# First cross attention of a six-layer decoder: row maxima turned by themselves and added to the turned scores by a product of 8 rows

## The chip, the cores and the metric

The kernel runs as one program on one core of a Trainium2 chip. The metric is device time in microseconds (us) from start to end of one execution. The engines are TensorE (PE in the rows, PEld its weight loads), VectorE (DVE), ScalarE (ACT), GpSimd (POOL) and SyncE (SP), which starts DMAs. Each engine works through its own instructions in the order in which they are written, and engines wait for each other by semaphores.

## The reference

Six layers follow each other on x of 8 sequences of 256 tokens with 512 channels, each with a residual sum and a layer norm behind it. The change lies in the second of them, the cross attention to ctx (8 x 256 tokens of 256 channels) with 32 heads of 16 channels:

```python
q = (x @ Wq).reshape(b, n, N_HEADS, HEAD_DIM)
k, v = jnp.split(ctx @ Wkv, 2, axis=-1)
...
q = apply_axial_rope(q, pos_map)
k = apply_axial_rope(k, ctx_pos_map)
scale = 1.0 / np.sqrt(HEAD_DIM).astype(np.float32)
logits = jnp.einsum('bqhd,bkhd->bhqk', q, k) * scale
w = jax.nn.softmax(logits, axis=-1)
attn = jnp.einsum('bhqk,bkhd->bqhd', w, v)
...
x = _layernorm(x + attn @ Wout + bout)
```

The fourth layer is a causal self attention with 16 heads; the same function of the kernel builds it.

## The kernel before

`small_attention` (L964) builds both layers: `xattn0` calls it with 32 heads, not causal (tiles named c_...), `attn1` with 16 heads, causal (tiles named a_...). For every sequence b it projects x and ctx, turns the rows of q and k by the rotary tables, splits each number into a high and a low float16 part, and writes them into `q_stack` and `k_stack`: four slots of 16 channels for a head. Slots 0 to 2 hold the high and low parts, so that one product over the slots gives the score in more than float16. PE turns the stacks (L1205) into `qS` and `kS`, where channels lie on partitions.

Each head has its scores computed twice. `scores` (L1247, two products of 128 x 256 into a bank of `psS`) has queries on partitions, and DVE takes each query's maximum from it (`rowmax`, L1421, into `peak`). `scores_turned` (L1266, two products of 128 x 256 into a bank of `psT`) has keys on partitions, which the product with v needs. There the maximum must be taken off along the free axis, and slot 3 does that: `k_stack` holds the constant 1024 in the first channel of slot 3, and once the maxima of a group of 8 heads are known, DVE writes -maximum/1024 into the first channel of slot 3 of `q_stack` (`fill_slots`, L1428). PE then turns these 8 heads' stacks a second time (`turn_peaks`, L1215, 8 transposes), and ACT moves the result over `qS` (L1391, 128 x 1024). ACT then takes the exponential (`expo`, L1337) and its high part (L1094), POOL the low part (`low_p`, L1144), and PE multiplies by v (`pv`, L117 to L119, 12 products of 17 columns). POOL clears the first channel of slot 3 for each new q (L1138).

The order of work is a table by hand. One step t is one head: PE issues `scores`, `scores_turned`, `pv` and then the pieces that the table gives for slot t mod 32 (projections, transposes of x, of stacks "sk", of maxima "peak", of the output "o", output projection "y"). The other engines loop over the same t and treat a piece one step later. A batch's 32 heads are one round of 32 slots; the maxima of groups are turned in slots 29, 5, 13 and 21. The pieces share two banks `psP` in turn, so a piece waits until the one before the last has been moved out. `scores_turned` waits at the first head of each group until the group's maxima are in place.

```python
def scores_turned(b, h):
    ...
    for m in range(NT):
        out = S[:, m * N:m * N + N - q0]
        last = pe.matmul(out, kS[:, b % 2, k_of(h), m * P:(m + 1) * P], qS[:, b % 2, h // HB, q0:N],
                         start=True, stop=not causal, skip_group_check=True)
```

Of the kernel before, what the change touches and what calls it, by code (L numbers as in the profile page):

```python
# [16 lines left out]
P = 128  # L17
# [946 lines left out]
def small_attention(nc, G, W, tag, H, D, KVH, causal, from_ctx, bias_dram, at, w, low, fed=None):  # L964
# [16 lines left out]
    KH = H if HB > 1 else KVH  # L981
    with Scope(nc, tag, low) as sc:
# [13 lines left out]
        shift = sc.sb("shift", [P, 1], F32)  # L996
# [13 lines left out]
        s.slot_clear, s.stack_ready, s.inv_ready = sc.sem("slot_clear"), sc.sem("stack_ready"), sc.sem("inv_ready")  # L1010
# [45 lines left out]
        def frees_bank(kind, n):  # L1056
            if kind == "sk":
                return "act" if sk_uses[n][0] == "q" else "dve"
            return "act" if kind == "peak" else "dve"
# [42 lines left out]
        with nc.Block() as block:  # L1102
# [15 lines left out]
            def _(pool):  # L1118
                pool.memset(shift[:, :], -1.0 / SHIFT).then_inc(s.zeroed, 1)
                pool.memset(q_stack[:, :, :, :, 3, :], 0.0).then_inc(s.zeroed, 1)  # L1120
                pool.memset(k_stack[:, :, :, 3, 1:D], 0.0).then_inc(s.zeroed, 1)
                pool.memset(k_stack[:, :, :, 3, 0:1], SHIFT).then_inc(s.zeroed, 1)
# [48 lines left out]
            def _(pe):  # L1171
# [21 lines left out]
                def turn_stack(b, j):  # L1193
                    kind, n, b0, nb = sk_uses[j]
                    if from_ctx:
                        pe.wait_ge(s.stack_ready, unit(b, kind, n) + 1)
                        if kind == "q":
                            pe.wait_ge(s.slot_clear, NT * b + n + 1)
# [57 lines left out]
                def scores_turned(b, h):  # L1256
# [6 lines left out]
                    for m in range(NT):  # L1263
# [28 lines left out]
                for t in range(FIRST, LAST):  # L1292
# [6 lines left out]
                    for kind, b, n in pieces_at(t):  # L1299
# [3 lines left out]
                        if kind == "sk" and b == 0 and n == 0:  # L1303
                            pe.wait_ge(s.zeroed, 8 if HB > 1 else 6)
# [4 lines left out]
                        elif kind == "peak":  # L1309
                            turn_peaks(b, n)  # L1310
# [20 lines left out]
            def _(act):  # L1331
# [7 lines left out]
                def q_stack_is_free(b):  # L1339
                    if b >= 2:  # L1340
                        act.wait_ge(s.bank_ready, use["peak", b - 2, NG - 1] + 1)
# [17 lines left out]
                for t in range(FIRST, LAST):  # L1359
                    if own_pieces(t):  # L1360
                        own.high(act, own_pieces(t))
                    for kind, b, n in pieces_at(t - 1):
                        rows = slice(n * P, (n + 1) * P)
                        turned_stack = kind == "sk" and frees_bank(kind, n) == "act"
                        if kind in ("x", "o", "v", "kv", "peak") or turned_stack or (kind == "q" and not from_ctx):
# [24 lines left out]
                        elif kind == "peak":  # L1390
# [18 lines left out]
            def _(dve):  # L1409
# [7 lines left out]
                def rowmax(b, h):  # L1417
                    a = b * H + h
                    dve.wait_ge(s.s_ready, a + 1)
                    S = SB[a % 2][:, 0:EW].rearrange("p (r m) -> p r m", r=PIECES)  # L1420
                    dve.tensor_reduce(peak[:, h, :], S, X_AXIS, ALU.max).then_inc(s.m_done, 1)  # L1421
# [86 lines left out]

                if HB > 1:
# [3 lines left out]
                if not from_ctx:  # L1513
                    dve.wait_ge(s.zeroed, 8 if HB > 1 else 6)
                for t in range(FIRST, LAST):
                    if own_pieces(t):
                        own.low(dve, own_pieces(t))
                    for kind, b, n in pieces_at(t - 1):
# [4 lines left out]
                        elif kind == "sk" and frees_bank(kind, n) == "dve":  # L1523
                            if from_ctx and b == 0 and n == 0:
                                dve.wait_ge(s.zeroed, 8 if HB > 1 else 6)
# [3 lines left out]
                            move_stack(dve.tensor_copy, b, n).then_inc(s.bank_dve, 1)  # L1529
                        elif kind == "y":  # L1530
                            measure(b, n)
                    if (found := peak_head(t)) is not None:
                        b, h = found
                        rowmax(b, h)
                        if h % GH == GH - 1:
# [1345 lines left out]
```

## Time and profile before

| what | us |
|---|---|
| median of 3 runs | 3251.03 |
| lowest and highest run | 3241.36, 3251.85 |
| the profiled execution | 3245.8 |
| its span, first to last instruction | 3244.0 |
| first cross attention in it, steps t = 0 to 255 | 758.98 to about 1222 |
| one round of 32 heads in it, middle of the layer | 61.44 |

The profiled execution lies 5.2 us below the median of the runs and between the lowest and the highest. In the rows, a matmul's duration reaches beyond the start of the next one, because matmuls are pipelined: how long TensorE is held by one is read from start to start. An entry "x4" merges four instructions; its time is from the start of the first to the end of the last. "128*128 128x256" is a stationary operand of 128 rows by 128 columns and a moving one of 256 columns. PEclk is the granted share of TensorE's 2.4 GHz.

### The profile page before, as it was taken

The page shows a single profiled execution, that of the slowest core. Times are in us where ns is not written, and L with a number is a line of the kernel's source. Part 1 is how long each engine was busy: PE and PEld are TensorE (multiplying, and loading weights), DVE is VectorE, ACT ScalarE, POOL GpSimd, SP SyncE. Part 2 cuts the span into 40 slices and gives each one's busy share as a digit, 9 for nine tenths or more (in the row PEclk, how much of TensorE's full clock was granted, in tenths as well). Part 3 has the DMA queues.
Part 4 walks back from the last instruction along what each step waited for, and adds up shares of the span by engine and source line. Part 5 has one row for each costly group of instructions (what it writes and reads, how often), then busy time and mean ns, then how long its engine had stood idle before and what let it go on. Part 6 is the DMA issues. An engine that isn't in the chain of part 4 may idle for free. (4 is left out here: it accounts for less than half of the span.)

```text
span 3244.0 us, 64425 instructions
## 1 busy us (share of the span) xinstructions
PE 2827.4 (87%) x24738; PEld 2004.9 (62%) x24738; DVE 2104.0 (65%) x4863; ACT 1773.2 (55%) x3844; POOL 1431.7 (44%) x1539
## 2 busy tenths in 40 slices
PE   5999999967888887999999878989999999975786
PEld 3666666635666665777777656667666676652343
DVE  6677777667777776655555557766555555555896
ACT  4555555546878884333333267755444444454885
POOL 3444444435878884544454425551111112213563
PEclk8999999988989997999999989999999999987998
DMA  5000000010000012000000011002000110022000
GB/s 174 24 1 2 1 1 1 1 43 1 2 2 2 2 47 93 27 8 8 1 1 1 1 56 34 21 2 75 24 30 31 36 40 1 1 78 72 14 20 27
DMA packets 47124, 81.75 MB, mean 25 GB/s; under 512 B 5730, under 2 KB 15972, under 8 KB 46692
## 3 DMA queue, kind: packets, MB, share of 16 engines
q1 hardware_dynamic: 46820, 77.64, 7.2%
q8 instruction: 198, 3.24, 0.4%
q14 instruction: 106, 0.87, 0.1%
HBM read 73.44 MB, written 4.19 MB: 24 GB/s over the span
## 5 line engine op out<-in xcount | busy, mean ns | idle before, releaser
L1144 POOL TENSOR_TENSOR c_pT<-c_prob,c_pT 128x512 f16<-128x512 f32 x256 | 296.2, 1172 | 100.9 <-ACT c_pT L1094 98.5
L2027 POOL TENSOR_TENSOR c_prob<-c_prob,c_inv 128x512 f32<-128x512 f32 x128 | 133.1, 1042 | 302.1 <-DVE c_inv L2245 302.1
L789 DVE SCALAR_TENSOR_TENSOR a_pT<-psT,a_kvh_t,a_pT 128x256 f16<-128x256 f32 (+1 forms) x256 | 94.6, 411 | 169.0 <-ACT a_pT L695 169.0
L1421 DVE TENSOR_REDUCE c_peak<-psS 128x2 f32<-128x512 f32 x256 | 170.7, 684 | 36.6 <-PE psS L1247 34.0
L1144 POOL TENSOR_TENSOR a_pT<-a_prob,a_pT 128x384 f16<-128x384 f32 x128 | 120.8, 950 | 157.9 <-ACT a_pT L1094 157.2
L1337 ACT ACTIVATE c_prob<-psT 128x512 f32<-128x512 f32 x256 | 154.8, 605 | 62.2 <-PE psT L1266 41.6
L1094 ACT CAST c_pT<-c_prob 128x512 f16<-128x512 f32 x256 | 158.6, 620 | 0.0
L2161 ACT ACTIVATE c_prob<-c_prob,c_negmax 128x256 f32<-128x256 f32 x256 | 127.8, 501 | 55.2 <-DVE c_negmax L2237 54.2
L488 POOL TENSOR_TENSOR a_q_rot<-a_q_cos,a_q_sin 128x512 f32<-128x512 f32 x64 | 87.9, 1373 | 155.8 <-DVE a_q_sin L808 155.8
L507 POOL TENSOR_TENSOR a_prob<-a_prob,a_inv 128x128 f32<-128x128 f32 x128 | 52.4, 410 | 220.3 <-DVE a_inv L782 220.3
L1677 POOL TENSOR_TENSOR f_ch<-f_h,f_c 128x256 f32<-128x256 f32 x88 | 76.2, 866 | 142.6 <-DVE f_h L1894 142.4
L2169 ACT CAST c_pT<-psT 128x512 f16<-128x512 f32 x128 | 74.7, 583 | 110.1 <-PE psT L2039 110.1
L1899 DVE TENSOR_TENSOR f_chs<-f_ch,f_chs 128x768 f16<-128x768 f32 x88 | 107.4, 1220 | 33.1 <-ACT f_chs L1827 32.4
L695 ACT ACTIVATE a_pT<-psT,a_kvh_t 128x256 f16<-128x256 f32 (+1 forms) x256 | 93.2, 418 | 56.3 <-PE psT L534 56.3
L2039 PE MATMUL psT<-ident,c_prob 128*128 128x128 f32 x512 | 83.0, 286 | 44.5 <-POOL c_prob L2027 44.5
L2373 POOL TENSOR_TENSOR f_hg<-f_h,f_g 128x512 f32<-128x512 f32 x64 | 81.4, 1273 | 90.1 <-DVE f_h L2579 90.1
L1247 PE MATMUL psS<-c_kS,c_qS 128*128 128x256 f16 x512 | 105.6, 292 | 16.6 <-DVE c_peak L1421 14.0
L1266 PE MATMUL psT<-c_qS,c_kS 128*128 128x256 f16 x512 | 106.7, 293 | 7.6 <-ACT c_prob L1337 7.0
L1811 ACT ACTIVATE f_sil<-psS 128x256 f32<-128x256 f32 x48 | 18.4, 383 | 171.8 <-PE psS L119 171.8
L2249 DVE TENSOR_TENSOR c_pT<-psT,c_pT 128x512 f16<-128x512 f32 x128 | 87.7, 685 | 32.0 <-ACT c_pT L2169 32.0
L1678 POOL TENSOR_TENSOR f_ch<-f_ch 128x256 f32<-128x256 f32 x88 | 104.3, 1186 | 6.9
L2237 DVE CUSTOM_DVE_ANT_0 c_prob<-psS,c_hide_rows 128x256 f32<-128x256 f32 x256 | 97.0, 418 | 15.6 <-PE psS L119 15.6
(629 smaller groups left out, 11369.4 us busy)
## 6 DMA issues: line engine op xcount, KB each, us to landing
c_feed<-in_L_ffn_w1T SPq DMA_DIRECT2D x16, 512.0 KB, 3.6
c_feed<-in_L_ffn_w2T SPq DMA_DIRECT2D x16, 512.0 KB, 3.5
x_all<-in_x SPq DMA_DIRECT2D x8, 512.0 KB, 7.3
a_ring<-in_L_attn_WqT SPq DMA_DIRECT2D x8, 512.0 KB, 5.6
a_ring<-in_L_attn_WoutT SPq DMA_DIRECT2D x8, 512.0 KB, 4.2
a_feed<-in_L_xattn_Wq SPq DMA_DIRECT2D x8, 512.0 KB, 3.7
c_feed<-in_L_xattn_Wo SPq DMA_DIRECT2D x8, 512.0 KB, 4.0
c_feed<-in_L_ffn_w3T SPq DMA_DIRECT2D x8, 512.0 KB, 3.6
```

The lines of the kernel that those rows point to most:

```text
L789: last = dve.scalar_tensor_tensor(pT[1][:, r, m, m * P:N], T[:, m * N + m * P:(m + 1) * N], kvh_t[:, b % 2, m, H + h:H + h + 1], pT[0][:, ...
L1094: copy(pT[0][:, c % NPH, :], prob[:, c % NPX, :]).then_inc(p_high(c)[0], 1)
L1144: pool.tensor_tensor(pT[1][:, c % NPH, :], prob[:, c % NPX, :], pT[0][:, c % NPH, :], ALU.subtract)\
L1247: last = pe.matmul(S[:, first:first + w], qS[:, b % 2, h // HB, n * P:(n + 1) * P], kS[:, b % 2, k_of(h), 0:w], start=True, stop=not causa ...
L1266: last = pe.matmul(out, kS[:, b % 2, k_of(h), m * P:(m + 1) * P], qS[:, b % 2, h // HB, q0:N], start=True, stop=not causal, skip_group_che ...
L1337: act.activation(prob[:, c % NPX, :], ST[c % 2][:, 0:EW], ACT.Exp).then_inc(s.e_done, 1)
L1421: dve.tensor_reduce(peak[:, h, :], S, X_AXIS, ALU.max).then_inc(s.m_done, 1)
L1678: pool.tensor_tensor(ch[:, r, 2, :], ch[:, r, 0, :], ch[:, r, 1, :], ALU.add)\
L1899: dve.tensor_tensor(chs[1][:, t % 2, :, :], ch[:, t % 2, :, :], chs[0][:, t % 2, :, :], ALU.subtract).then_inc(s.ch_lo.handle, 1)
L2027: pool.tensor_tensor(prob[:, h % NPB, :, :], prob[:, h % NPB, :, :], inv[:, h % NPB, :].rearrange("p (n a) -> p n a", a=1).broadcast_to([P ...
L2161: last = act.activation(prob[:, r, n, :], prob[:, r, n, :], ACT.Exp, scale=-1.0, bias=negmax[:, r, n:n + 1], accum_out=sums[:, r, n:n + 1])
L2237: last = dve.tensor_tensor_reduce(prob[:, r, n, :], SB[h % NS][:, n * N:(n + 1) * N], hide, 1.0, BIG, ALU.add, ALU.min, negmax[:, r, n:n + 1])
```

## The change

In the cross attention (`by_row`, not causal) slot 3 stays zero. PE turns the maxima of a group themselves: two float32 transposes of 128 x 8 (`turn_peak_rows`), which give 8 rows of 256. DVE moves them out of the bank, scaled by -1/1024, into `peak_rows` (`move_peaks`). In `scores_turned` each of the two products is followed by a further product into the same place: its stationary operand `pick` has 8 rows by 128 columns, holds 1024 in the row of the head and zero in the other seven, and is made once by DVE; its moving operand is the 8 rows of `peak_rows`. `fill_slots`, the second turning of the stacks, ACT's move over `qS` and POOL's clearing go away in this layer. In the causal layer `fill_slots` becomes one reduction and two products of 4 columns, where it was one maximum of 4 and one product of 8.

```diff
+    by_row = not causal
+        late = sc.sb("late", [P, GH], F32) if causal else None
+        peak_rows = sc.sb("peak_rows", [GH, NG, N], F16) if by_row else None
+        pick = sc.sb("pick", [GH, GH, P], F16) if by_row else None
...
-                    if kind == "q":
-                        pool.memset(q_stack[:, b % 2, n, :, 3, 0:1], 0.0).then_inc(s.slot_clear, 1)
...
+                def turn_peak_rows(b, g):
+                    pe.wait_ge(s.m_done, b * H + (g + 1) * GH)
+                    for n in range(NT):
+                        last = pe.transpose(bank_of("peak", b, g)[0:GH, n * P:(n + 1) * P],
+                                            peak[:, g * GH:(g + 1) * GH, n], G.ident[:, :])
+                    last.then_inc(s.bank_ready, 1)
...
-                                         start=True, stop=not causal, skip_group_check=True)
-                        if causal:
+                                         start=True, stop=False, skip_group_check=True)
+                        if by_row:
+                            last = pe.matmul(out, pick[:, h % GH, :], peak_rows[:, h // GH, q0:N], start=False, stop=True,
+                                             skip_group_check=True)
+                        else:
...
-                    if causal:
-                        step(dve.tensor_tensor(peak[:, heads, 1], peak[:, heads, 1], peak[:, heads, 2], ALU.max))
-                    dve.tensor_tensor(q_stack[:, b % 2, :, heads, 3, 0], peak[:, heads, 0:NT].rearrange("p h n -> p n h"),
-                                      shift[:, 0:1].rearrange("p (n h) -> p n h", n=1).broadcast_to([P, NT, GH]),
-                                      ALU.mult).then_inc(s.slot_done, 1)
+                    step(dve.tensor_reduce(late[:, :], peak[:, heads, 1:3], X_AXIS, ALU.max))
+                    slots = q_stack[:, b % 2, :, heads, 3, 0]
+                    scale = shift[:, 0:1].broadcast_to([P, GH])
+                    dve.tensor_tensor(slots[:, 0, :], peak[:, heads, 0], scale, ALU.mult)
+                    dve.tensor_tensor(slots[:, 1, :], late[:, :], scale, ALU.mult).then_inc(s.slot_done, 1)
+
+                def move_peaks(b, g):
+                    dve.wait_ge(s.bank_ready, use["peak", b, g] + 1)
+                    if b:
+                        dve.wait_ge(s.st_ready, H * (b - 1) + (g + 1) * GH)
+                    dve.tensor_scalar(peak_rows[:, g, :], bank_of("peak", b, g)[0:GH, 0:N], -1.0 / SHIFT, None, ALU.mult)\
+                        .then_inc(s.bank_dve, 1)
...
+                if by_row:
+                    dve.tensor_scalar(pick[:, :, :], G.ident_h[0:GH, 0:GH].rearrange("p (h a) -> p h a", a=1)
+                                      .broadcast_to([GH, GH, P]), SHIFT, None, ALU.mult).then_inc(s.zeroed, 1)
```

On TensorE, slot 13 of a round in the middle of the layer, before (moving operand first, then the stationary one; c_oT, c_o_rows are the output's tiles):

```order
L1222 MATMUL psP<-ident,c_o_rows 128x128 x4
L1247 MATMUL psS<-c_kS,c_qS 128x256 x2
L1266 MATMUL psT<-c_qS,c_kS 128x256 x2
L117 MATMUL psO<-c_v_ones_11216,c_pT_11223 128x17
...
L1205 MATMUL psP<-ident_h,c_q_stack 128x128 x8
L1215 MATMUL psP<-ident_h,c_q_stack 128x128 x8
```

The same place after:

```order
L1232 MATMUL psP<-ident,c_o_rows 128x128 x4
L1257 MATMUL psS<-c_kS,c_qS 128x256 x2
L1276 MATMUL psT<-c_qS,c_kS 128x256
L1279 MATMUL psT<-c_peak_rows,c_pick 128x256
L1276 MATMUL psT<-c_qS,c_kS 128x256
L1279 MATMUL psT<-c_peak_rows,c_pick 128x256
L117 MATMUL psO<-c_v_ones_11216,c_pT_11224 128x17
...
L1208 MATMUL psP<-ident_h,c_q_stack 128x128 x8
L1215 MATMUL psP<-ident,c_peak 8x128 x2
```

The two turned products of a head, which stood side by side, now alternate with the two of 8 rows, and the 8 transposes of the group have become 2.

On VectorE at the same slot and the next, before:

```order
L1327 COPY c_kS<-psP 64x8x128
L1328 COPY c_kS<-psP 64x8x128
L1421 TENSOR_REDUCE c_peak<-psS 128x2
L1428 TENSOR_TENSOR c_q_stack<-c_peak,c_shift 128x2x8
L1463 TENSOR_TENSOR c_oT_11211<-psP,c_oT_11210 128x4x128
L1421 TENSOR_REDUCE c_peak<-psS 128x2 x3
```

After:

```order
L1340 COPY c_kS<-psP 64x8x128
L1341 COPY c_kS<-psP 64x8x128
L1437 TENSOR_REDUCE c_peak<-psS 128x2
L1486 TENSOR_TENSOR c_oT_11211<-psP,c_oT_11210 128x4x128
L1437 TENSOR_REDUCE c_peak<-psS 128x2
L1452 TENSOR_SCALAR c_peak_rows<-psP 8x256
L1437 TENSOR_REDUCE c_peak<-psS 128x2 x2
```

The write into the stack ahead of the output's low part is gone, and the move of the turned maxima stands one maximum later.

## Rows read from the trace of the kernel before

**Rows 1.** Stretches: start:end, length, busy us of each engine (instructions), granted clock, DMA.

```profile
core 0: us, PE busy (x) PEld busy (x) DVE busy (x) ACT busy (x) POOL busy (x), PEclk, DMA share, GB/s
933.86:995.30 61.44, 53.49 (x698) 40.05 (x697) 47.68 (x86) 48.87 (x86) 49.74 (x47) 0.89 0.01 2
956.55:959.96 3.41, 3.21 (x34) 2.97 (x35) 3.33 (x6) 2.32 (x6) 3.41 (x5) 0.50 0.02 5
963.38:970.20 6.82, 5.29 (x51) 3.99 (x52) 4.03 (x7) 4.13 (x6) 2.96 (x3) 0.50 0.00 0
990.68:994.10 3.42, 3.42 (x41) 2.77 (x42) 1.86 (x4) 3.32 (x6) 2.34 (x3) 0.50 0.02 5
...
758.98:811.15 52.17, 43.70 (x582) 31.95 (x581) 39.26 (x70) 46.30 (x82) 42.49 (x40) 0.93 0.01 2
811.15:1179.55 368.40, 319.53 (x4178) 239.06 (x4177) 286.04 (x516) 293.85 (x518) 299.04 (x278) 0.89 0.01 2
1179.55:1222.00 42.45, 32.00 (x545) 25.08 (x544) 26.32 (x47) 36.43 (x67) 37.66 (x35) 0.97 0.27 89
```

**Rows 2.** Waits of PE in 933.86:995.30: who waited for whom, us, times, longest.

```profile
PE psP L1215 <- DVE c_oT L1463: 3.3, 1, 3.3
PE psP L1215 <- DVE c_q_stack L1428: 1.6, 3, 0.8
PE psS L1247 <- DVE c_peak L1421: 1.1, 2, 0.6
```

**Rows 3.** Timeline of PE over one step without a piece: start, us, instruction.

```profile
975.59 0.38 PE L1247 MATMUL psS<-c_kS,c_qS 128*128 128x256 f16 x2
975.81 0.38 PE L1266 MATMUL psT<-c_qS,c_kS 128*128 128x256 f16 x2
976.03 0.17 PE L117 MATMUL psO<-c_v_ones,c_pT 128*128 128x17 f16 x1
...
976.33 0.38 PE L1247 MATMUL psS<-c_kS,c_qS 128*128 128x256 f16 x2
```

**Rows 4.** Timeline of PE around products with few rows, in two other layers.

```profile
1352.83 0.17 PE L1754 MATMUL psO<-ident_h 128*128 128x8 f16 x1
1352.93 0.61 PE L1757 MATMUL psO<-f_wts,f_row_pick 2*128 2x256 f16 x4
1353.47 0.28 PE L117 MATMUL psP<-f_a_part,f_wB 128*128 128x256 f16 x1
...
110.95 0.49 PE L534 MATMUL psT<-ident,a_prob 128*128 128x128 f32 x3
111.38 0.31 PE L602 MATMUL psS<-ident,a_kvh 32*128 32x32 f32 x2
111.62 0.28 PE L117 MATMUL psO<-a_pT,a_v 128*128 128x256 f16 x1
```

**Rows 5.** Timeline of PE around two transposes with 2 stationary columns, in another layer.

```profile
1341.76 0.17 PE L1728 MATMUL psO<-ident_h 128*128 128x8 f16 x1
1341.79 0.38 PE L1730 MATMUL psO<-ident,f_top 128*2 128x128 f32 x2
1342.01 0.27 PE L117 MATMUL psS<-f_xT,f_wug 128*128 128x256 f16 x1
```

**Rows 6.** VectorE by line: durations ns least/median/most, first and last start.

```profile
L1428 DVE TENSOR_TENSOR c_q_stack<-c_peak,c_shift x32: 229/733/4248, 754.8 to 1209.1; 128x16 f16<-128x16 f32 x32
L1489 DVE TENSOR_TENSOR c_o_rows<-psO,c_inv x32: 423/424/426, 789.1 to 1227.4; 128x256 f32<-128x256 f32 x32
L1427 DVE TENSOR_TENSOR a_peak<-a_peak x32: 166/564/956, 1890.4 to 2159.9; 128x4 f32<-128x4 f32 x32
```

**Rows 7.** Timeline: one long write into the stack, what followed, the layer's start.

```profile
960.07 4.24 DVE L1428 TENSOR_TENSOR c_q_stack<-c_peak,c_shift 128x16 f16<-128x16 f32 x1
964.17 0.68 DVE L1463 TENSOR_TENSOR c_oT<-psP,c_oT 128x512 f16<-128x512 f32 x1
964.91 1.04 PE L1215 MATMUL psP<-ident_h,c_q_stack 128*128 128x128 f16 x8 [3.34 <-DVE c_oT L1463]
...
714.98 1.15 DVE L236 TENSOR_TENSOR c_wkv<-c_ring,c_wkv 128x1024 f16<-128x1024 f32 x1
```

More of the change, by code:

```diff
@@ L995, in small_attention @@
         peak = sc.sb("peak", [P, H, PIECES], F32)
-        shift = sc.sb("shift", [P, 1], F32)
+        late = sc.sb("late", [P, GH], F32) if causal else None
+        shift = None if by_row else sc.sb("shift", [P, 1], F32)
+        peak_rows = sc.sb("peak_rows", [GH, NG, N], F16) if by_row else None
+        pick = sc.sb("pick", [GH, GH, P], F16) if by_row else None
         inv = sc.sb("inv", [P, NT, GH], F32)
@@ L1009, in small_attention @@
         s.rot_parts, s.rot_ready, s.rot_hi = sc.sem("rot_parts"), sc.sem("rot_ready"), sc.sem("rot_hi")
-        s.slot_clear, s.stack_ready, s.inv_ready = sc.sem("slot_clear"), sc.sem("stack_ready"), sc.sem("inv_ready")
+        s.stack_ready, s.inv_ready = sc.sem("stack_ready"), sc.sem("inv_ready")
         s.r_biased, s.chain, s.var_ready, s.rstd_ready, s.x_done = (
@@ L1058, in frees_bank @@
                 return "act" if sk_uses[n][0] == "q" else "dve"
-            return "act" if kind == "peak" else "dve"
+            return "act" if kind == "peak" and not by_row else "dve"
         use, freed, hi_at, v_at = {}, [], {}, {}
@@ L1118, in _ @@
             def _(pool):
-                pool.memset(shift[:, :], -1.0 / SHIFT).then_inc(s.zeroed, 1)
                 pool.memset(q_stack[:, :, :, :, 3, :], 0.0).then_inc(s.zeroed, 1)
-                pool.memset(k_stack[:, :, :, 3, 1:D], 0.0).then_inc(s.zeroed, 1)
-                pool.memset(k_stack[:, :, :, 3, 0:1], SHIFT).then_inc(s.zeroed, 1)
+                if by_row:
+                    pool.memset(k_stack[:, :, :, 3, :], 0.0).then_inc(s.zeroed, 1)
+                else:
+                    pool.memset(shift[:, :], -1.0 / SHIFT).then_inc(s.zeroed, 1)
+                    pool.memset(k_stack[:, :, :, 3, 1:D], 0.0).then_inc(s.zeroed, 1)
+                    pool.memset(k_stack[:, :, :, 3, 0:1], SHIFT).then_inc(s.zeroed, 1)
                 pool.memset(v_ones[0][:, :, :, :, D:VW], 1.0).then_inc(s.zeroed, 1)
@@ L1196, in turn_stack @@
                         pe.wait_ge(s.stack_ready, unit(b, kind, n) + 1)
-                        if kind == "q":
-                            pe.wait_ge(s.slot_clear, NT * b + n + 1)
                     else:
@@ L1303, in _ @@
                         if kind == "sk" and b == 0 and n == 0:
-                            pe.wait_ge(s.zeroed, 8 if HB > 1 else 6)
+                            pe.wait_ge(s.zeroed, 7 if HB > 1 else 6)
                         if kind == "x":
@@ L1309, in _ @@
                         elif kind == "peak":
-                            turn_peaks(b, n)
+                            (turn_peak_rows if by_row else turn_peaks)(b, n)
                         elif kind == "o":
@@ L1340, in q_stack_is_free @@
                     if b >= 2:
-                        act.wait_ge(s.bank_ready, use["peak", b - 2, NG - 1] + 1)
+                        act.wait_ge(s.bank_ready, (last_sk(b - 2, "q") if by_row else use["peak", b - 2, NG - 1]) + 1)
                 def k_stack_is_free(b):
@@ L1364, in _ @@
                         turned_stack = kind == "sk" and frees_bank(kind, n) == "act"
-                        if kind in ("x", "o", "v", "kv", "peak") or turned_stack or (kind == "q" and not from_ctx):
+                        turned_peaks = kind == "peak" and not by_row
+                        if kind in ("x", "o", "v", "kv") or turned_stack or turned_peaks or (kind == "q" and not from_ctx):
                             bank = bank_of(kind, b, n)
@@ L1389, in _ @@
                             move_stack(act.copy, b, n).then_inc(s.bank_act, 1)
-                        elif kind == "peak":
+                        elif turned_peaks:
                             act.copy(qS[:, b % 2, GB * n:GB * (n + 1), :],
@@ L1420, in rowmax @@
                     S = SB[a % 2][:, 0:EW].rearrange("p (r m) -> p r m", r=PIECES)
+                    if by_row and b and h % GH == 0:
+                        dve.wait_ge(s.bank_ready, use["peak", b - 1, h // GH] + 1)
                     dve.tensor_reduce(peak[:, h, :], S, X_AXIS, ALU.max).then_inc(s.m_done, 1)
@@ L1507, in normalize @@
                                       ALU.subtract, ALU.mult).then_inc(s.x_done, 1)
+                if by_row:
+                    dve.tensor_scalar(pick[:, :, :], G.ident_h[0:GH, 0:GH].rearrange("p (h a) -> p h a", a=1)
+                                      .broadcast_to([GH, GH, P]), SHIFT, None, ALU.mult).then_inc(s.zeroed, 1)
                 if HB > 1:
@@ L1513, in _ @@
                 if not from_ctx:
-                    dve.wait_ge(s.zeroed, 8 if HB > 1 else 6)
+                    dve.wait_ge(s.zeroed, 7 if HB > 1 else 6)
                 for t in range(FIRST, LAST):
@@ L1524, in _ @@
                             if from_ctx and b == 0 and n == 0:
-                                dve.wait_ge(s.zeroed, 8 if HB > 1 else 6)
+                                dve.wait_ge(s.zeroed, 7 if HB > 1 else 6)
                             dve.wait_ge(s.bank_ready, use[kind, b, n] + 1)
@@ L1529, in _ @@
                             move_stack(dve.tensor_copy, b, n).then_inc(s.bank_dve, 1)
+                        elif kind == "peak" and by_row:
+                            move_peaks(b, n)
                         elif kind == "y":
@@ L1534, in _ @@
                         rowmax(b, h)
-                        if h % GH == GH - 1:
+                        if causal and h % GH == GH - 1:
                             fill_slots(b, h // GH)
```

1 line of the change is left out of this document (added).

## The prediction

> **What bounds the kernel now.** I read the stretches first, round by round. The layer's middle repeats every 61.44 us, one round of 32 heads, and in a round TensorE is busy for 53.49 us against 47.68 to 49.74 of the other three engines [rows 1]. Idle are 61.44 - 53.49 = 7.95 us. Second, the waits of TensorE in that round: 3.3 us once for the output's low part, 1.6 in three waits for the write into slot 3, 1.1 for a maximum [rows 2]. Both waits of L1215, 4.9 us, belong to the work that the change replaces; about 3 us do not. Third, the timeline of a step without a piece: TensorE goes from one step's first product to the next in 976.33 - 975.59 = 0.74 us with no gap [rows 3]. So TensorE runs nearly through, and what is added to its queue is paid for except where it waits today.
>
> Fourth, the clock. Three stretches of a round, 3.41, 6.82 and 3.42 us, stand at 0.50, that is at 1.2 GHz and not 2.4; TensorE is busy there for 3.21 + 5.29 + 3.42 = 11.9 us [rows 1]. At full clock the same work would take 6.0 less, so a round holds 53.49 - 6.0 = 47.5 us of full-clock work.
>
> **What goes away.** The write into slot 3 takes 229 to 4248 ns for 16 columns, while DVE work that reads one operand from PSUM is constant (423 to 426 ns) [rows 6]. The long one comes once a round, in six rounds; in the one shown it runs from 960.07 to 964.31, the output's low part starts behind it, and TensorE stands for 3.34 us ahead of the turning [rows 7]. The move that replaces it has 256 columns from PSUM on 8 partitions; nearest is the row of 0.42 us with 256 columns out of PSUM [rows 6], so 4 x 0.42 a round on DVE, where the write took 4.24 and three shorter ones. DVE has 61.44 - 47.68 = 13.8 us free in a round, which cover it. TensorE waits for the move only at a group's first head, two steps after the turning. DVE's maxima queue behind its wait, but the next maximum's scores stand behind the turning on TensorE anyway.
>
> L1215's 8 transposes took 1.04 us at the lower clock, (1.04 - 0.3)/7 = 0.10 each from start to start, so about 0.05 each at the full one and 0.45 a group [rows 7]. The two new ones have a stationary operand of 8 columns: the pair with 2 columns takes 1342.01 - 1341.79 = 0.22 us, the neighbours included [rows 5]. That saves 0.23 a group, 0.9 a round. ACT's move and POOL's clearing cost nothing now except at the end, since both engines have over 11 us free in a round [rows 1].
>
> **What is added.** Per head two products of 256 columns. In the step shown the two of L1266 hold TensorE for 976.03 - 975.81 = 0.22 us, 0.11 each [rows 3]. But the new ones have 8 rows of stationary operand and stand between products of 128 rows. The trace has such neighbours in two other layers [rows 4]. The four products of 2 rows start 0.11 apart (0.61 us for four, the last 0.27 long, so it starts at 1353.27), yet the product of 128 rows behind them starts at 1353.47, 0.20 later. The other way round: the third transpose of L534 starts at 110.95 + 0.49 - 0.27 = 111.17, and the one of 32 rows at 111.38, again 0.20 later, where its own kind follows after 0.11. And the 8-column product ahead of the 2 rows holds TensorE for 0.10 us, where the same product ahead of transposes with 128 rows holds it for 0.03 [rows 4, 5]. Each change between full and few rows thus costs some 0.09 us, both ways. A head now goes full, few, full, few, full: four gaps of 0.20 = 0.80 us where 0.22 stood, **0.58 us more a head**, 18.6 a round. The bounds: 0.22 a head if 8 rows were to behave like full ones, 0.58 if like 2 and 32. I take 0.58, since 8 lies between two kinds that both pay.
>
> The rule of the Trainium skill that speaks against this change stands in TensorEngine Tiling, Key Properties: a change of tiling mode, not of tile alone, drains TensorE. The gaps of 0.20 agree with it; the page has no price.
>
> **The sum for a round:** 47.5 - 0.9 + 18.6 = 65.2 us of TensorE's own work at full clock, 3.8 above today's 61.44 even if every wait and every slow stretch went. I add 1.0 for waits that stay (the 1.1 for maxima and others shrink as TensorE comes later) and 1.2 for less than one slow stretch of 3.4 us: 67.4, **+6.0 a round**. Six such rounds (368.40 us [rows 1]) give +36.
>
> The first round has 43.70 us busy in 52.17 at 0.93 [rows 1]: 7% of the clock are 3.7 us of lost time, nearly all in busy time as in the middle, so 40.3 us of work; 40.3 - 0.9 + 18.6 = 58.0, +5.8, with 2 for waits and clock +8. The last round has 32.00 in 42.45 at 0.97, about 31 of work; three groups are turned, 31 - 0.7 + 18.6 = 48.9, +6.5, with 0.5 for waits +7. At the layer's start DVE makes `pick`, 1024 columns out of SBUF; a two-operand step of that size takes 1.15 us [rows 7], and DVE's splitting of the first weights stands behind it: +1 (0 to 1.2). In the causal layer each of 32 groups gets one more step of a few columns on DVE. Its nearest row is 166 to 956 ns, the upper part a wait like slot 3's [rows 6]; DVE's slack hides most of it: +1 (0 to +5).
>
> 36 + 8 + 7 + 1 + 1 = **+53 us**. On the profiled execution's 3245.8 that is 3299; on the median, which is 5.2 higher, 3304. I predict 3302.
>
> **Rivals.**
>
> *Few rows cost nothing extra.* For it: the products of 2 rows among themselves go 0.11 apart [rows 4]. Against it: all four kinds of gap at their edges. Then a head gains 0.22 and a round holds 47.5 - 0.9 + 7.0 = 53.6 us; the waits of L1215 go and 3.0 of idle stay; one slow stretch that is left costs another 1.3; that makes 53.6 + 3.0 + 1.3 = 57.9, -3.5 a round, -21 for six; first and last round about 0 and -1, `pick` +1. **3225 on the profiled time: faster.** It decides as soon as a change of rows costs under about 0.04 us: a round then holds 47.5 - 0.9 + 32 x 0.38 = 58.8 and 2.6 for waits and clock, today's time. Chance 0.13.
>
> By the Trainium skill's TensorE: Matmul & The Clock Gate, Back-to-back issue gap, a product takes its columns through 2.4 GHz and 2.5 ns, 109 ns here whatever its rows, and the time would be this rival's. The 0.11 of like neighbours agrees, the 0.20 at the edges does not.
>
> *Half the price*, 0.38 to 0.5 a head, because the weights of one kind get loaded under the products of the other: a round at 59 to 63 plus 2, total 3246 to 3280. Against it: in both directions the row shows the full gap. Chance 0.08.
>
> *The clock stays as it is.* With 12 us of busy time a round at 1.2 GHz as now, a round needs 65.2 + 6 + 1 = 72, +11: six rounds +66, first and last +18, small terms to +6, 3336. For it: TensorE stands still in the added gaps. Against it: the longest stop, 3.34 us, goes. Chance 0.10.
>
> *The stall does not go*, because the new move is held up as the write was: in a round bound by TensorE about +3 each, 3320. The constant PSUM rows speak against it. Chance 0.03, inside the range.
>
> **How the numbers follow.** The forecast's own case, 0.66, runs from 3283 (every wait and slow stretch gone: 6 x 3.8 + 5.8 + 6.5 + 0.7 = 36, with a little of slack on the base) to 3325. The range takes in the clock case and the upper part of half price: 3270 to 3340, and leaves out the cheap rival and the rest of half price. About 0.3% is what a measurement of this kernel can tell from no change, 10 us: faster 0.13 (the first rival), same 0.05 (the lower half of half price), slower 0.82.
>
> **What would show it.** In the changed profile the starts of L1276 and L1279 alternate 0.20 apart, a step without a piece takes about 1.3 us in place of 0.74, a round 66 to 69 us with TensorE busy for nearly all of it. DVE has no step over 1 us in the layer's middle and the moves L1452 take 0.4. If the starts lie 0.11 apart, the price of few rows was wrong and the time falls to the first rival's. If they lie 0.20 apart and the time is nevertheless lower, the work of a round was counted too high or hides where other engines set the pace.

## The result and the profile after

The changed kernel takes 3315.22 us (median of five runs, 3311.73 to 3337.09) where the kernel before takes 3250.76 beside it (3241.36 to 3251.85): a ratio of 1.022, with a 95% interval of 1.0201 to 1.024. It is 64.5 us slower; forecast were 3302, within 3270 to 3340.

The page's first part answers for the whole span (busy us, share, instructions; then the granted clock in 40 slices). This execution was the longest of the five, 3337.09 us; its granted clock over the span is 0.946, where the other four have 0.956 to 0.958. So the rounds are read further down from a second profile of the same kernel, of 3314.54 us.

```profile
PE 2985.3 (90%) x25058; PEld 2013.5 (60%) x25058; DVE 2082.5 (62%) x4896; ACT 1750.3 (52%) x3812; POOL 1431.4 (43%) x1521
PEclk8999999977999996899999989999999999997898
```

TensorE's timeline over one head answers to [rows 3] and [rows 4]:

```profile
976.90 0.38 PE L1257 MATMUL psS<-c_kS,c_qS 128*128 128x256 f16 x2
977.12 0.27 PE L1276 MATMUL psT<-c_qS,c_kS 128*128 128x256 f16 x1
977.32 0.28 PE L1279 MATMUL psT<-c_peak_rows,c_pick 8*128 8x256 f16 x1
977.53 0.28 PE L1276 MATMUL psT<-c_qS,c_kS 128*128 128x256 f16 x1
977.75 0.28 PE L1279 MATMUL psT<-c_peak_rows,c_pick 8*128 8x256 f16 x1
977.96 0.18 PE L117 MATMUL psO<-c_v_ones,c_pT 128*128 128x17 f16 x1
...
978.27 0.38 PE L117 MATMUL psP<-c_wkv,c_cT 128*128 128x512 f16 x1
```

The four turned products start 0.20, 0.21, 0.22 and 0.21 us apart, and from the head's first product to the product behind the head it is 978.27 - 976.90 = 1.37 us, where 0.74 stood [rows 3].

On VectorE, the move and `pick`, as the groups of lines L1452 and L1533 (least, median, most ns), answer to [rows 6] and [rows 7]:

```profile
L1452 DVE TENSOR_SCALAR c_peak_rows<-psP x32: 400/410/414, 766.8 to 1296.1; 8x256 f16<-8x256 f32 x32
L1533 DVE TENSOR_SCALAR c_pick<-ident_h x1: 2301/2301/2301, 712.4 to 712.4; 8x1024 f16<-8x1024 f16 x1
```

The stretches of the second profile of the changed kernel (labelled e11 below), the answer to [rows 1]: first round, four rounds, two rounds, last round; and all the waits of TensorE in 824:1290, the answer to [rows 2]:

```profile
core 0: us, PE busy (x) PEld busy (x) DVE busy (x) ACT busy (x) POOL busy (x), PEclk, DMA share, GB/s
766.59:824.30 57.71, 57.71 (x623) 33.11 (x620) 37.70 (x70) 44.06 (x80) 44.25 (x39) 1.00 0.00 1
824.30:1089.99 265.69, 264.43 (x2947) 154.03 (x2944) 180.20 (x344) 184.25 (x329) 198.24 (x177) 1.00 0.01 2
1089.99:1228.23 138.24, 137.62 (x1475) 78.18 (x1472) 90.19 (x172) 92.18 (x165) 99.10 (x89) 0.95 0.01 2
1228.23:1291.05 62.82, 62.82 (x577) 30.33 (x574) 25.14 (x45) 35.08 (x64) 38.47 (x35) 0.65 0.19 60
...
PE psP L1232 <- DVE c_kS L1341: 1.1, 6, 0.2
```

Each stretch runs from a round's first turned product to the next round's; the last one ends with the start of the layer's last head. A round is 265.69 / 4 = 66.42 us at full clock, and TensorE hardly waits: 1.1 us in 466. In the last round it is busy for all 62.82 us and the granted clock is 0.65 on the mean: of the two levels, 1.2 GHz held for 0.7 of it, some 44 us.

### The profile page after: what moved, and what is told of

Same layout as the page of the kernel before. It is cut to its first block and busy times, and to the rows that moved or that the text cites. A ratio compares the mean times of both kernels' runs of the same rounds, so it can differ in the third digit from the quotient of the medians.

```text
span 3335.0 us, 65102 instructions
## 1 busy us (share of the span) xinstructions
PE 2985.3 (90%) x25058; PEld 2013.5 (60%) x25058; DVE 2082.5 (62%) x4896; ACT 1750.3 (52%) x3812; POOL 1431.4 (43%) x1521
## 5 line engine op out<-in xcount | busy, mean ns | idle before, releaser
L1276 PE MATMUL psT<-c_qS,c_kS 128*128 128x256 f16 x512 | 152.2, 297 | 0.0
L1279 PE MATMUL psT<-c_peak_rows,c_pick 8*128 8x256 f16 x512 | 151.1, 295 | 0.0
L2447 PE MATMUL psS<-f_wq,f_xq 128*128 128x512 f16 x256 | 70.3, 425 | 42.2 <-DVE f_h L2607 35.4
```

Source lines behind the costliest of these rows:

```text
L1279: last = pe.matmul(out, pick[:, h % GH, :], peak_rows[:, h // GH, q0:N], start=False, stop=True, skip_group_check=True)
L2447: last = pe.matmul(U[2 * (j % 2) + i][:, :], xq[:, t % 2, i * KE + k, :], w12[i][:, k, c * E:(c + 1) * E], start=k == 0, stop=k == KE - 1)
```

## The experiments

Theory A: a change between products of 128 rows and of few rows holds TensorE for some 0.1 us, and that makes the loss. Theory B: the further products themselves, or their operands and waits, make it. A second question is what the stall on the slot's write [rows 7] was, and what it was worth. Ratios are times over that of the kernel before, measured beside each run.

**All rows (e1).** Both new operands get 128 rows, of which 120 hold zeros; columns, waits and order stay.

```diff
-        peak_rows = sc.sb("peak_rows", [GH, NG, N], F16) if by_row else None
-        pick = sc.sb("pick", [GH, GH, P], F16) if by_row else None
+        peak_rows = sc.sb("peak_rows", [P, NG, N], F16) if by_row else None
+        pick = sc.sb("pick", [P, GH, P], F16) if by_row else None
...
+                    pool.memset(peak_rows[:, :, :], 0.0).then_inc(s.zeroed, 1)
```

> The changed kernel with pick and peak_rows widened from 8 to 128 rows (the other 120 rows are zero), so that every product on the way has 128 rows; nothing else differs. Theory A (a change between few and full rows holds TensorE some 0.10 us, four times a head): the starts of the products lie 0.11 us apart again, a step without a piece takes 0.96 us and not 1.37, and the time falls from 3315 to 3220 to 3240, below the kernel before. Theory B (the price lies in two more products that add to a bank, whatever their rows): the gaps stay at 0.20 and the time at 3310 to 3320.

Measured: 3217.6 us (3216.06 to 3220.45), ratio 0.9901, interval 0.9884 to 0.9918. TensorE's timeline over a head, and the stretch of a round:

```profile
940.23 0.38 PE L1258 MATMUL psS<-c_kS,c_qS 128*128 128x256 f16 x2
940.45 0.27 PE L1277 MATMUL psT<-c_qS,c_kS 128*128 128x256 f16 x1
940.55 0.27 PE L1280 MATMUL psT<-c_peak_rows,c_pick 128*128 128x256 f16 x1
940.66 0.27 PE L1277 MATMUL psT<-c_qS,c_kS 128*128 128x256 f16 x1
940.77 0.27 PE L1280 MATMUL psT<-c_peak_rows,c_pick 128*128 128x256 f16 x1
940.88 0.17 PE L117 MATMUL psO<-c_v_ones,c_pT 128*128 128x17 f16 x1
...
941.19 0.38 PE L1216 MATMUL psP<-ident,c_peak 128*8 128x128 f32 x2
...
929.54:985.70 56.16, 54.26 (x739) 41.60 (x737) 43.57 (x86) 45.39 (x83) 49.62 (x45) 1.00 0.01 2
```

The same products with the same columns now start 0.10 to 0.11 apart, a head takes 941.19 - 940.23 = 0.96 us, a round 56.16. Sixteen times the rows make the kernel faster by 98 us, a little more than was expected. Four changes cost 1.37 - 0.96 = 0.41 us a head, 0.10 each. Theory A stands, B is out.

The loads of the stationary operand (PEld) show what differs at a change. Here is the load of `pick` for a head's first product with it, in the changed kernel and then in e1:

```profile
977.32 0.09 PEld L1279 LDWEIGHTS psT<-c_peak_rows,c_pick 8*128 8x128 f16 x1 [0.21 <-issue]
...
940.45 0.10 PEld L1280 LDWEIGHTS psT<-c_peak_rows,c_pick 128*128 128x128 f16 x1
```

With 128 rows the load starts together with the product before it, at 940.45, and its own product follows at 940.55. With 8 rows it starts only with its own product, at 977.32, so it is not hidden. The load takes 0.09 to 0.10 us, as much as a change costs; that nothing else is in the price is not shown.

**Half the changes (e2).** The changed kernel with its four turned products in the order full, full, few, few. In this order the kernel's outcome is another one; the products, their sizes and their number are the same, so the run serves for its time alone.

```diff
...
+                    for m in range(NT if by_row else 0):
+                        last = pe.matmul(S[:, m * N:m * N + N], pick[:, h % GH, :], peak_rows[:, h // GH, :],
+                                         start=False, stop=True, skip_group_check=True)
```

> The changed kernel with the order of a head's four turned products full, full, few, few in place of full, few, full, few: as many products, two changes of rows a head in place of four. Theory A: 2 x 0.10 x 256 = 51 us less where TensorE sets the pace, a step without a piece 1.17 us, 3260 to 3285. Theory B: no difference, 3310 to 3320.

Measured: 3247.1 us (3245.53 to 3252.51), ratio 0.9994 (0.998 to 1.0008). TensorE's timeline, a round, and the last round:

```profile
949.97 0.38 PE L1276 MATMUL psT<-c_qS,c_kS 128*128 128x256 f16 x2
950.28 0.39 PE L1282 MATMUL psT<-c_peak_rows,c_pick 8*128 8x256 f16 x2
950.60 0.18 PE L117 MATMUL psO<-c_v_ones,c_pT 128*128 128x17 f16 x1
...
941.77:1002.38 60.61, 59.64 (x738) 36.17 (x736) 43.81 (x86) 45.78 (x83) 49.64 (x45) 1.00 0.01 2
1184.21:1230.81 46.60, 45.57 (x577) 25.11 (x575) 24.56 (x45) 34.23 (x63) 37.50 (x34) 0.87 0.24 81
```

A pair takes 0.31 and 0.32 where two alike without a change take 0.22 [rows 3]: 0.10 for each change. Rounds of 56.16, 60.61 and 66.42 us stand for none, two and four changes a head. The time came out below what was expected, most of all by the last round: 62.82 - 46.60 = 16.2 us less, at a granted clock of 0.87 in place of 0.65.

**No product (e4).** The changed kernel without L1279; the maxima are turned and moved but not taken off.

```diff
-                                         start=True, stop=False, skip_group_check=True)
-                        if by_row:
-                            last = pe.matmul(out, pick[:, h % GH, :], peak_rows[:, h // GH, q0:N], start=False, stop=True,
-                                             skip_group_check=True)
-                        else:
+                                         start=True, stop=not causal, skip_group_check=True)
+                        if causal:
```

> The changed kernel without the two products of 8 rows (the maxima are turned and moved but never enter the turned scores, so no maximum is taken off there). Theory A and B alike: all of their price goes. If TensorE were the only limit, 256 x 0.63 = 161 us less than 3315, 3154; since the other engines have 48 to 50 us of work in a round and share waits, a round of 54 to 57 us, 3185 to 3220. It gives the floor against which full rows (theory A: 0.22 us a head more, at most 56 us) are read.

Measured: 3202.73 us (3201.13 to 3203.68), ratio 0.9851 (0.9834 to 0.9867). A round of it:

```profile
925.39:979.40 54.01, 49.51 (x675) 36.55 (x672) 42.90 (x86) 45.16 (x83) 49.53 (x45) 0.97 0.01 2
```

So the products as such, 0.22 us a head or 56 in the layer, cost 3217.6 - 3202.7 = 15 us in e1: without them TensorE has 54.01 - 49.51 = 4.5 us of idle time in such a round, which takes most of them.

**The write with one operand (e3).** The kernel before, with the slot's write scaled by a constant in place of a second operand.

```diff
+                    if not causal:
+                        dve.tensor_scalar(q_stack[:, b % 2, :, heads, 3, 0],
+                                          peak[:, heads, 0:NT].rearrange("p h n -> p n h"),
+                                          -1.0 / SHIFT, None, ALU.mult).then_inc(s.slot_done, 1)
+                        return
```

> The kernel before with the write into slot 3 of the cross attention made by a product with a constant (one operand from SBUF) in place of a product with the tile shift (two operands); all else as before. If the write's 4.24 us once a round is a wait that its second operand brings, it falls to 0.2 to 0.5 us, TensorE's stop of 3.3 us goes, and six rounds give 3.3 x 6 = 20: 3222 to 3235. If TensorE's stop only moves to another wait: 3243 to 3252.

Measured: 3250.94 us, ratio 0.9997 (0.9983 to 1.0012). VectorE's group of the write, and one of the long ones in its timeline:

```profile
L1429 DVE TENSOR_SCALAR c_q_stack<-c_peak x32: 207/704/4234, 760.1 to 1216.0; 128x16 f16<-128x16 f32 x32
...
967.01 4.22 DVE L1429 TENSOR_SCALAR c_q_stack<-c_peak 128x16 f16<-128x16 f32 x1
```

The wait stayed: that the second operand makes it was wrong. What the long writes have in common is GpSimd. Here is its timeline in the kernel before, beside the write from 960.07 to 964.31 [rows 7]:

```profile
959.61 1.16 POOL L1139 TENSOR_TENSOR c_q_stack<-c_part,c_q_stack 128x512 f16<-128x512 f32 x1
960.73 1.15 POOL L1144 TENSOR_TENSOR c_pT<-c_prob,c_pT 128x512 f16<-128x512 f32 x1
961.84 1.26 POOL L1162 TENSOR_TENSOR ln_r<-x_all,c_bias 128x512 f32<-128x512 f32 x1
963.07 1.15 POOL L1144 TENSOR_TENSOR c_pT<-c_prob,c_pT 128x512 f16<-128x512 f32 x1
```

GpSimd runs four steps without a pause, the last ends at 964.22, and the write ends 0.09 later. The other five long writes of the layer stand beside the same four steps and end 0.08 to 0.09 after the fourth. In the changed kernel's causal layer a reduction and a product of a few columns stand side by side on VectorE, as their groups show:

```profile
L1442 DVE TENSOR_REDUCE a_late<-a_peak x32: 161/161/163, 1982.5 to 2249.8; 128x4 f32<-128x8 f32 x32
L1445 DVE TENSOR_TENSOR a_q_stack<-a_peak,a_shift x32: 175/378/854, 1982.7 to 2250.0; 128x4 f16<-128x4 f32 x32
```

The product varies fivefold, the reduction not at all. That led to the next run.

**The write by a reduction (e6).** The kernel before; the maxima go into the slot as they are, by a reduction over an axis of length 1, and slot 3 of the k stack holds -1.

```diff
+                    if not causal:
+                        dve.tensor_reduce(q_stack[:, b % 2, :, heads, 3, 0],
+                                          peak[:, heads, 0:NT].rearrange("p h (n a) -> p n h a", a=1),
+                                          X_AXIS, ALU.max).then_inc(s.slot_done, 1)
+                        return
...
-                pool.memset(k_stack[:, :, :, 3, 0:1], SHIFT).then_inc(s.zeroed, 1)
+                pool.memset(k_stack[:, :, :, 3, 0:1], SHIFT if causal else -1.0).then_inc(s.zeroed, 1)
```

> The kernel before, but the maxima go into slot 3 as they are, by a reduction over an axis of length 1 (one operand, SBUF to SBUF), and slot 3 of the k stack holds -1 in place of 1024. Theory C, only two-operand and scalar steps of VectorE are held while GpSimd works back to back, a reduction is not (in the causal layer after, the reduction of 128 x 8 takes 0.161 to 0.163 us in all 32 instances, the product beside it 0.175 to 0.854): the write takes 0.16 to 0.3 us each time, the stop of 3.3 us and the waits of 1.6 a round go, a round comes to 57 to 59, 3220 to 3237. Rival D, any step with source and target in SBUF is held: the write keeps its 4.2 us once a round, 3250. Rival E, the stop goes but other work ends as late (the output's low part, the shared banks): write short, round 60.5 to 61.4, 3243 to 3250.

Measured: 3209.76 us (3208.43 to 3211.55) beside 3252.24, ratio 0.9871 (0.9855 to 0.9888). It came out below the range of theory C. The group of the write, the six middle rounds, and one write with the GpSimd step beside it:

```profile
L1429 DVE TENSOR_REDUCE c_q_stack<-c_peak x32: 223/225/228, 762.8 to 1173.8; 128x16 f16<-128x16 f32 x32
...
817.52:1144.44 326.92, 298.04 (x4179) 223.60 (x4177) 255.94 (x516) 289.22 (x515) 297.02 (x277) 0.98 0.01 2
...
843.08 1.15 POOL L1139 TENSOR_TENSOR c_q_stack<-c_part,c_q_stack 128x512 f16<-128x512 f32 x1
843.53 0.23 DVE L1429 TENSOR_REDUCE c_q_stack<-c_peak 128x16 f16<-128x16 f32 x1
```

The write never waits any more, though GpSimd is as busy as before: the one shown begins and ends while a step of GpSimd runs. The six rounds take 326.92 us where they took 368.40 [rows 1], 41.5 less or 6.9 each. Of these, 319.53 - 298.04 = 21.5 us are busy time of TensorE, for the same products, as the granted clock rises from 0.89 to 0.98; the other 20.0 are idle time: the waits of L1215 fall from 30.2 to 6.9 us in the six rounds, and others grow a little. This one step alone brings at least as much as the change brings with operands of 128 rows: 3209.76 against 3217.6 (e1) and 3213.66 (e7 below), whose intervals reach into this one's. The Trainium skill, SBUF — State Buffer, Who interferes with whom, says that VectorE and GpSimd share a pair of ports, that a step of VectorE with two operands in SBUF contends with GpSimd's reads, and that a reduction never contends on this chip. The 0.223 to 0.228 us of this run and the long write of [rows 7] agree, and so does the reduction that ran beside GpSimd's step. For one operand the page makes it depend on a faster mode of the step; e3's step was held for 4.2 us, and no run here shows in which mode it ran.

**How many rows (e5, e9).** The 128-row operands of e1, of which the product reads 64 or 32 rows.

```diff
-                            last = pe.matmul(out, pick[:, h % GH, :], peak_rows[:, h // GH, q0:N], start=False, stop=True,
+                            last = pe.matmul(out, pick[0:64, h % GH, :], peak_rows[0:64, h // GH, q0:N], start=False, stop=True,
```

> The additional product reads 64 rows of the widened operands (the other 56 below them zero), everything else as with 128 rows. Theory A, any row count other than that of the neighbours costs one change each way: starts 0.20 apart in the turned products, a round of 66 us, 3310 to 3320. Rival, the price falls with the difference in rows: 64 rows would cost half or less of it, gaps of about 0.15, a round near 60 to 62, 3250 to 3275. Second rival, only small counts (2, 8, 32) pay: gaps of 0.11, 3218.

> As the 64-row form, with 32 rows. The price of a change of rows should be the same (starts 0.20 to 0.21 apart, a bare step 1.37 us, a round at full clock 66.4 us). Between 8 rows (3315, 169 us of the layer at 1.2 GHz in the profiled run) and 64 rows (3295, 54 us) only the granted clock differs. If the time at the lower clock grows as rows are taken away, 32 rows lie between, 3298 to 3312; if it has another cause (the making of the operands, which 64 and 32 rows share), 3293 to 3297; if 32 rows count as 8 do, 3312 to 3318.

Measured: 3295.11 us (3292.42 to 3296.55, ratio 1.0134, 1.0117 to 1.0151) with 64 rows and 3292.69 (3290.32 to 3295.26, ratio 1.013, 1.0113 to 1.0147) with 32. A change each way with 64 rows, then a middle round and the last one of the two, 64 rows first:

```profile
991.04 0.27 PE L1277 MATMUL psT<-c_qS,c_kS 128*128 128x256 f16 x1
991.24 0.28 PE L1280 MATMUL psT<-c_peak_rows,c_pick 64*128 64x256 f16 x1
991.46 0.28 PE L1277 MATMUL psT<-c_qS,c_kS 128*128 128x256 f16 x1
...
956.99:1023.52 66.53, 66.22 (x739) 38.64 (x736) 45.06 (x86) 46.02 (x83) 49.56 (x45) 1.00 0.01 2
1223.09:1271.21 48.12, 48.12 (x576) 27.03 (x574) 24.79 (x45) 34.81 (x64) 38.13 (x35) 0.96 0.24 78
```

```profile
957.53:1023.96 66.43, 66.11 (x739) 38.49 (x736) 45.07 (x86) 46.05 (x83) 49.58 (x45) 1.00 0.01 2
1223.23:1270.97 47.74, 47.74 (x577) 26.84 (x574) 24.78 (x45) 34.59 (x64) 37.83 (x35) 0.97 0.24 79
```

A round at full clock is 66.5 and 66.4 us, as with 8 rows: the price doesn't fall with the difference in rows, half the rows pay all of it. But the time is 20 us below the changed kernel's, and the last round shows where most of it lies: 47.74 at 0.97 against 62.82 at 0.65. Neither of the two expectations that put 32 rows nearer to 8 held; the time lies at the lower edge of the third, and the next run tests its reason, the making of the operands.

**8 of 128 rows (e10), and the changed kernel again (e11).** Is it the 8 rows, or that e5 and e9 make their operands otherwise? e10 makes them 128 rows wide and reads 8, and differs from e9 in that alone; e11 is the changed kernel unaltered, on the same chip.

```diff
-                            last = pe.matmul(out, pick[0:32, h % GH, :], peak_rows[0:32, h // GH, q0:N], start=False, stop=True,
+                            last = pe.matmul(out, pick[0:GH, h % GH, :], peak_rows[0:GH, h // GH, q0:N], start=False, stop=True,
```

> The operands are made 128 rows wide as in the 32-, 64- and 128-row forms, but the product reads only the 8 rows of the change. The forms with 32 and 64 rows ran 20 us below the changed kernel at the same gaps, with less time at 1.2 GHz. If the 8 rows themselves keep the clock down, this form comes to 3310 to 3318 with 120 us or more of the layer at 1.2 GHz in the profile. If it is the start of the layer (zeros made by GpSimd, other timing), it comes to 3290 to 3298 with about 50 us.

> The changed kernel once more, beside the form above on the same chip: 3311 to 3316, a span clock of 0.956 to 0.958, if its distance from the 32- and 64-row forms is not one of chips.

Measured: 3312.62 us (3311.39 to 3313.49) and 3315.57 (3314.54 to 3325.54). The last round of e10:

```profile
1229.82:1292.64 62.82, 62.82 (x576) 30.38 (x574) 25.13 (x45) 35.08 (x64) 38.47 (x35) 0.65 0.19 60
```

Its length is e11's to the hundredth, so the making of the operands is not the reason. With four changes a head, the number of rows that the product reads, 8 and not 32, decides whether the clock stays at 1.2 GHz for most of the last round, and the profile shows TensorE busy without a gap before and while it falls. The changes seem to bear on it too: e2, with 8 rows and two changes a head, has 0.87 in its last round. Why 8 rows count for less than 32 the profile does not show.

**`pick` later (e7).** The 128-row form; VectorE makes `pick` and the zeros directly ahead of its first maximum, where it stood idle for 5 us.

```diff
...
+                    if by_row and peak_head(t) == (0, 0):
+                        dve.memset(peak_rows[:, :, :], 0.0).then_inc(s.picked, 1)
+                        dve.tensor_scalar(pick[:, :, :], G.ident_h[:, 0:GH].rearrange("p (h a) -> p h a", a=1)
+                                          .broadcast_to([P, GH, P]), SHIFT, None, ALU.mult).then_inc(s.picked, 1)
```

> The 128-row form, with pick and the zeros of peak_rows made by VectorE directly ahead of the first maximum, where it stood idle for 5 us, not at the layer's start. If pick's 2.3 us at the start lie on the path, the way to the first scores falls from 42.8 to about 40 us and the time from 3217.6 to about 3215. If not, the time stays at 3217 to 3218. If the step now holds the first maxima, up to 3220.

Measured: 3213.66 us (3208.94 to 3215.14), ratio 0.9879 (0.9862 to 0.9895). From the layer's first GpSimd step to its first scores it is 39.8 us in the trace, where e1 took 42.8 and the kernel before 39.8: the step at the start had cost 3.0 us. The total's interval overlaps e1's, so the gain is seen in the stage and not settled in the time. The step itself is another than it seemed. GpSimd's first step beside `pick` in the changed kernel, and `pick` in e7:

```profile
712.39 1.80 POOL L1123 MEMSET c_q_stack<- 128x2048 f16 x1 [4.74 <-POOLq L95]
...
747.75 0.63 DVE L1563 TENSOR_SCALAR c_pick<-ident_h 128x1024 f16<-128x1024 f16 x1
```

In e7 it takes 0.63 us, with GpSimd idle since 746.78. At the layer's start it takes 2.30 (2.31 in e1, of e7's shape), and some 0.5 us of that lie behind the end of GpSimd's step at 714.19. So most of the 2.30 us looks like the stall of the slot's write over again; no run tests that by itself.

**The reduction in both layers (e8).** e6, and in the causal layer two reductions straight into the slots, in place of a maximum and a product.

```diff
-                        step(dve.tensor_tensor(peak[:, heads, 1], peak[:, heads, 1], peak[:, heads, 2], ALU.max))
...
+                        dve.tensor_reduce(slots[:, 0, :], peak[:, heads, 0:1], X_AXIS, ALU.max)
+                        dve.tensor_reduce(slots[:, 1, :], peak[:, heads, 1:3], X_AXIS, ALU.max).then_inc(s.slot_done, 1)
```

> The write of the maxima by a reduction in the causal layer too: one of 8 columns and one of 8 x 2 elements straight into the slots, and slot 3 of its k stack holds -1. If the finding of the write by reduction holds there as well, these writes take 0.16 to 0.2 us each (before, the product took up to 0.956 and a maximum stood ahead of it), TensorE's waits for it there fall to under 1 us, and the layer's turned stage from 279.8 to 276 to 279: 3206 to 3209. If DVE's slack hid all of it: 3209 to 3211. If the causal writes are held in spite of it: no shorter writes, 3210.

Measured: 3203.33 us (3202.33 to 3204.48) beside 3249.57, ratio 0.9854 (0.9837 to 0.987). In the causal layer, the group of the write and TensorE's wait for it; then that wait in the kernel before:

```profile
L1429 DVE TENSOR_REDUCE a_q_stack<-a_peak x32: 161/163/166, 1854.4 to 2118.2; 128x4 f16<-128x8 f32 x32
...
PE psP L1215 <- DVE a_q_stack L1429: 0.4, 1, 0.4
```

```profile
PE psP L1215 <- DVE a_q_stack L1428: 4.9, 7, 1.2
```

From the first to the last scores this layer takes 274.1 us where it took 279.8, more of a gain than was expected. The interval of the ratio overlaps e6's, so this step's gain by itself is seen in the stage. e8 is the fastest kernel of the study that leaves nothing out, 46 us below the kernel before and 112 below the changed one, and keeps the slot. It comes as low as e4, which leaves the subtraction out.

## Why the prediction was right

The sign and the mechanism held, and most of the size: 64.5 us more where 53 were forecast. The sum by stages, with the second profile of the changed kernel (e11) against the trace of before, each stretch cut alike (the last round to the start of the last head):

| term | forecast, us | measured, us |
|---|---|---|
| first round, 52.17 before | +8 | 57.71, +5.5 |
| six middle rounds, 368.40 before | +36 | 265.69 + 138.24 = 403.93, +35.5 |
| last round, 41.5 before | +7 | 62.82, +21.3 |
| layer's start to the first scores, 39.77 before | +1 | 42.83, +3.1 |
| causal layer's scores, 279.8 before | +1 | 278.0, -1.8 |
| sum | +53 | +63.6 |

The two profiled executions differ by 68.7 us; 5.3 of these lie ahead of the layer, whose first step of GpSimd starts at 711.54 and not at 706.29.

**The price of a change of rows** was read from four neighbours in other layers as 0.09 us, 0.58 a head. Measured are 1.37 - 0.74 = 0.63 a head in a step without a piece, and 0.10 for each change (e1, e2). The assumption that 8 rows behave like 2 and 32 is shown, and extends to 64. The Trainium skill, TensorEngine Tiling, Key Properties, says that a change of tiling mode drains TensorE. The runs agree with it, if products of few rows count as another mode: at equal columns the starts lie 0.20 to 0.22 us apart at 8 and 64 rows beside 128 and 0.10 to 0.11 at 128 (e5, e1). The rival of half the price, by which weights of one kind get loaded under products of the other, is out: the load of `pick` at 977.32 was not hidden (e1).

**The round** was put at 65.2 us of TensorE's work, with 1.0 of waits and 1.2 of slow clock. The work came to 66.1 and the waits to 0.2; the clock costs nothing in four rounds and 3.0 and 2.4 us in two. That the sum came out to 0.1 us, 67.4 forecast and 403.93 / 6 = 67.3 measured, is luck: the errors of the terms offset each other. **The first round** had 2 us for waits and clock in its +8; TensorE was busy for all 57.71 us at 1.00, so neither came.

**The step that failed in size is the last round's +7.** It was worked out with 0.5 us for waits and nothing for the clock, which had been 0.97 there [rows 1]. In the changed kernel 1.2 GHz held for 44 us of that round. It has fewer projections between the heads, 577 matmuls where a middle round has some 737, with as many products of 8 rows; that this is why the clock falls there is not shown. e9 and e10 price that: 62.82 - 47.74 = 15.1 us here, and some 5 in the two rounds ahead. Without it the last round would be 47.7, +6.2, close to the forecast. So the rival of a clock that stays low was right in the last round and not in the six for which it was written. The reason that it gave, the standstill in the gaps, does not suffice: 32 and 64 rows have the same gaps and 0.97 and 0.96 there. With 8 rows the gaps seem to count: with half of them e2 has 0.87.

**`pick`** was sized at 1.15 us by a step of 1024 columns and took 2.30, and 3.1 on the path, beyond the upper bound of 1.2. The columns were not what failed, since the same step takes 0.63 us where GpSimd stands idle (e7). **The causal layer's** +1 came out as -1.8, below its lower bound of 0; what made it faster was not tried by itself.

**What goes away** was rightly named and sized too low. The move took 0.40 to 0.41 us in all 32 instances, so the stall did go, but its worth is 41.5 us over six rounds (e6) where 4.9 us of waits a round were seen, the clock having come back with it (0.98 for 0.89). It stayed invisible in the changed kernel, whose TensorE had no room to gain it. The rival of free rows was put at 3225; the kernel in which a change of rows costs nothing because there is none, e1, takes 3217.6.

## What to carry to other kernels

A small product between large ones is not priced by its columns: look for a neighbour of another row count in any trace of the chip, and pad the operand to the neighbours' rows with zeros, or put products of like rows side by side, before giving up on it; the zeros were worth 98 us here. When a tiny VectorE step from SBUF to SBUF has a least time of 0.2 us and a most of 4, look at GpSimd's timeline beside it; a reduction over an axis of length 1 copied without that wait here, 0.22 to 0.23 us in all 32 instances. And first cure the stall that the change is meant to get around by itself: here that was a few lines and worth at least as much as the new scheme at its best.

## What the chip showed that was not expected

A stationary and moving operand of 64 rows pays the whole price of a change against 128, 0.10 us each way, as 8 and 32 do. At such a change the load of the stationary operand starts with its own product, where among products of 128 rows it starts 0.10 us earlier. Products of 8 rows, not of 32, kept the granted clock at 1.2 GHz for 44 of the last 62.8 us of the layer, with TensorE busy throughout. VectorE's write of 16 columns was held through four steps of GpSimd in a row, 4.2 us with two operands and with one, and ended under 0.1 us after the last; why the same write elsewhere gets through after a single step, 0.74 us, stays open.
